# The triangular masks of a banded attention, multiplied by VectorE instead of GpSimd

### What does this kernel compute?

```python
x = _layernorm(x + attention(x))      # window of +-256 positions around each query
x = _layernorm(x + quantised_linear(x))

# attention, per query chunk of 256 positions, against 3 * 256 keys
valid = (y >= xq) & (y <= xq + 2 * w) & (kpos >= 0) & (kpos < s)
scores = jnp.where(valid[None, None], scores, -jnp.inf)
probs = jax.nn.softmax(scores, axis=-1)
ctx = jnp.einsum('bhcxy,bcyhd->bcxhd', probs, v3)
```

### What does the change do?

The multiplications by the masks leave GpSimd's walk of `ORDER` and stand, word for word, in VectorE's, at the same event `S`. VectorE therefore does them after the splits of the round before and ahead of the two differences of the round itself. The semaphore is the same.

```diff
@@ block.vector
                 e.wait_ge(s_wfp, 2 * k + 2)
                 e.tensor_tensor(s3(wfd[i][:]), s3(wft[i][:]), bc(sc), op=ALU.mult).then_inc(s_wfd, 1)
+            elif kind == "S" and masked(ev[1]):
+                g = ev[1]
+                e.wait_ge(s_exp, g + 1)
+                for st in range(2):
+                    r = step_of(2 * g + st)[2]
+                    if r not in (0, 1, 4):
+                        continue
+                    c0, n, m0 = {0: (0, 256, 0), 1: (128, 128, 0), 4: (0, 128, 128)}[r]
+                    p = pf[g % 2][:].rearrange("p (h q) -> p h q", h=2)[
+                        :, :, st * 256 + c0:st * 256 + c0 + n]
+                    m = mask[:, m0:m0 + n].unsqueeze(1).broadcast_to([128, 2, n])
+                    ins = e.tensor_tensor(p, p, m, op=ALU.mult)
+                ins.then_inc(s_mask, 1)
             elif kind == "P":
@@ block.gpsimd
-            elif kind == "S" and masked(ev[1]):
...
-                ins.then_inc(s_mask, 1)
```

More of the change, by code:

```diff
@@ L339, in build_nc @@
     s_bias = sem("bias_step")
+    s_mask = sem("probs_masked")
     s_p = sem("probs_split")
@@ L357, in build_nc @@
     s_xtl = sem("xt_lo")
-    s_mask = sem("probs_masked")
     s_wfp = sem("wf_rounded")
```

### Where does the old version spend its time?

The page is one execution under the profiler, slowest core; times in us unless marked ns, Lnnn a source line. Parts: engine busy times, 40 slices in busy tenths (PEclk is TensorE's granted clock), DMA queues, the critical chain, the costliest instruction groups (busy, mean ns, idle before and its releaser), DMA issues.

```text
span 1480.9 us, 30501 instructions; the slowest of 8 cores (1475.0 to 1480.9 us)
## 1 busy us (share of the span) xinstructions
PE 1318.7 (89%) x11904; PEld 831.6 (56%) x11904; DVE 753.0 (51%) x1044; ACT 708.3 (48%) x1046; POOL 325.1 (22%) x260
## 2 busy tenths in 40 slices
PE   3876799999999999999999999965668989999976
PEld 2554567767757767667766766654423444444432
DVE  2577744334433334443333434445466767686771
ACT  2322155455555555555555556677423443434342
POOL 0134321212211212212122112232322313131210
PEclk8999899999999999999999999999789999999988
DMA  8242220001000001010000000035420221201001
GB/s 259 96 125 58 65 76 26 9 30 41 23 30 23 9 30 40 23 30 8 26 27 9 12 9 12 13 115 181 129 75 29 72 86 57 81 34 43 29 15 43
DMA packets 74735, 77.72 MB, mean 52 GB/s; under 512 B 21600, under 2 KB 59744, under 8 KB 74336
## 3 DMA queue, kind: packets, MB, share of 16 engines
q1 hardware_dynamic: 74592, 75.76, 17.0%
HBM read 54.77 MB, written 20.97 MB: 51 GB/s over the span
## 4 chain that ended last, share of the span: by engine, by line
PE 57%; DVE 16%; issue 10%; ACT 9%; POOL 4%; SPq 1%; DMA 1%; DVEq 1%; ACTq 0%; POOLq 0%
PE pv L495 10%; PE pj L422 8%; PE pj L423 8%; PE pj L424 8%; PE sps L468 6%; PE pj L437 3%; PE pj L439 3%; PE pj L438 3%; DVE eq L877 3%; POOL pf L938 2%; PE pj L399 2%; ACT pf L658 1%; PE pff L566 1%; PE pff L567 1%; PE pff L568 1%
## 5 line engine op out<-in xcount | busy, mean ns | idle before, releaser
L742 DVE TENSOR_TENSOR pl<-pf,ph 128x1024 bf16<-128x1024 f32 x160 | 202.6, 1283 | 274.1 <-ACT ph L614 272.0
L938 POOL TENSOR_TENSOR pf<-pf,mask 128x256 f32<-128x256 f32 (+1 forms) x192 | 186.3, 992 | 680.2 <-ACT pf L658 680.2
L614 ACT ACTIVATE ph<-pf 128x1024 bf16<-128x1024 f32 x160 | 165.6, 1054 | 84.0 <-POOL pf L938 83.9
L658 ACT ACTIVATE pf<-sps,killb 128x1024 f32<-128x1024 f32 (+2 forms) x232 | 179.6, 846 | 2.3 <-PE sps L468 2.0
L437 PE MATMUL pj<-wv_hi,xh 128*128 128x256 bf16 x528 | 144.8, 274 | 0.0
L438 PE MATMUL pj<-wv_lo,xh 128*128 128x256 bf16 x528 | 144.5, 274 | 0.0
L439 PE MATMUL pj<-wv_hi,xl 128*128 128x256 bf16 x528 | 144.5, 274 | 0.0
L566 PE MATMUL pff<-wf_hi,xth 128*128 128x512 bf16 x256 | 100.7, 393 | 39.8 <-DVE xtl L890 36.0
L495 PE MATMUL pv<-ph,va 128*64 128x256 bf16 (+1 forms) x1152 | 105.7, 263 | 31.6 <-DVE pl L742 23.2
L422 PE MATMUL pj<-xh,wk_hi 128*128 128x512 bf16 x296 | 113.1, 382 | 2.0 <-DVE xl L742 2.0
L423 PE MATMUL pj<-xl,wk_hi 128*128 128x512 bf16 x296 | 112.6, 380 | 0.0
(11 more groups left out here) (153 smaller groups left out, 2519.2 us busy)
## 6 DMA issues: line engine op xcount, KB each, us to landing
xst<-xt SPq DMA_DIRECT2D x20, 512.0 KB, 8.9
xr<-xq SPq DMA_DIRECT2D x16, 512.0 KB, 4.6
out<-ot SPq DMA_DIRECT2D x16, 512.0 KB, 2.8
raw<-wk SPq DMA_DIRECT2D x8, 512.0 KB, 3.5
raw<-wvt SPq DMA_DIRECT2D x8, 512.0 KB, 4.8
wfraw<-wf SPq DMA_DIRECT2D x16, 256.0 KB, 3.4
raw<-wq SPq DMA_DIRECT2D x8, 512.0 KB, 3.7
ctx_scr_hi<-cst_hi SPq DMA_DIRECT2D x64, 64.0 KB, 1.5
```

The lines of the kernel that those rows point to most:

```text
L614: return e.activation(dst, src, AF.Identity, bias=bias, scale=1.0)
L658: ins = e.activation(dst[:, :, p0:p0 + n], src[:, :, p0:p0 + n], AF.Exp, bias=killb[:, key:key + 1], scale=1.0)
L742: sub = lambda o, a, b: e.tensor_tensor(o, a, b, op=ALU.subtract)
L938: ins = e.tensor_tensor(p, p, m, op=ALU.mult)
```

### What were the times without the change?

| | |
|---|---|
| time, median of 3 runs | 1482.66 us (1482.12 to 1485.39) |
| the profiled execution's own time | 1482.49 us |
| its span on the slowest core | 1480.9 us |
| TensorE (PE) busy | 1318.7 us, 89% |
| VectorE (DVE) busy | 753.0 us, 51% |
| ScalarE (ACT) busy | 708.3 us, 48% |
| GpSimd (POOL) busy | 325.1 us, 22% |

### Did it help?

Change in run time: -1.0%.

The changed kernel takes 1468.02 us (median of 4 runs, 1467.53 to 1468.63) against 1482.86 us for the kernel before (median of 4 runs), 14.8 us less; the ratio is 0.9898, with a 95% interval of 0.9883 to 0.9914. The profiled execution took 1468.63 us, with a span of 1467.1 us on its slowest core.

A forecast was written before the change was run, and what follows sets the result against it. TensorE was taken to bound most of the attention stage, and a chain through GpSimd's masks the last head pair. Gains of 8.5, 1 (differences) and 1 us (filled rounds) sum to 10.5: 1482.66 - 10.5 = 1472.2 us, between 1467 and 1479.

The forecast's parts named there:

- last head pair: Ten unfilled rounds, 978 to 1056 us: mask waits fall from 1.05 to at most 0.2 us a round, 8.5 us gained.
- output stage: The stage behind the last head pair: should only start earlier, with no gain of its own.
- main mechanism: In each round's chain: VectorE masks faster than GpSimd, during ScalarE's second-group exponential, before any difference is ready, displacing nothing.
- filled rounds: Attention rounds filled by projection chunks, TensorE-bound: a faster mask only shortens rare bank waits, 1 us gained.
- larger group: TensorE's rare waits for a bank that VectorE splits late, 3.3 us in the largest group, which faster masks can shorten.
- term of 1 us for quicker differences: Last pair's chain: differences a little quicker without GpSimd beside them, about 1 us gained.
- The rival: VectorE's masks hold up splits freeing TensorE's banks: 9 us lost, half the gain gone, about 1486 us; chance of slower 0.04.
- The masks were estimated: On VectorE: 0.65 us for a mask of 512, 0.37 us for one of 256, about 90 us in all.

### Why was the prediction right, and where its terms were off?

The forecast was a gain of 10.5 us: 9.5 in the rounds of the last head pair, 1 in the rounds before, which projections fill, and none in the output stage. The gain was 14.8 us. The direction and the main mechanism held: VectorE's multiplications are shorter and hide behind the second exponential. The main cause of the gain is that the probabilities come through their masks about 1 us earlier in a round; ScalarE's wait for masks fell from 83.9 to 7.7 us. That counts in two places where it meets a wait, 6.5 us in the filled rounds and 5.6 us in the last pair (median core); the rest lies in the output stage. That the sum came out near is in part luck, as the terms missed in both directions.

- The filled rounds were put at 1 us of gain and gave 6.5 us, 774.0 to 767.5. This is the step that failed most. The trace of the kernel before had six waits of 0.82 us of TensorE for a bank, the memory that it writes a chunk's products to (3.3 us in four, 1.6 us in two); only the larger group was read, and it was taken as something to be shortened a little. All six were a value chunk's split queued behind two differences that the masks had delayed, and each cost 1.07 us of idle weight loads, 6.4 us together. With GpSimd's masks left alone and that one split taken ahead of the second difference the filled rounds took 768.1 us.
- The last head pair was put at 9.5 us and gave 5.6 us (94.7 to 89.1), 3.8 to 8.2 us by core. The forecast held the rest of the kernel fixed, and that step failed. GpSimd, free earlier, began its bias additions beside the last rounds, where two masks took 2.7 us instead of 1.1 and two differences 5.9 us instead of 2.4; and on seven of eight cores ScalarE waited 1.3 to 4.1 us for a store behind the weights' loads, which it did on none before. With the additions held back until the last difference the pair took 84.1 us, and with the two large loads moved as well 82.1 us, 12.6 us less than before. In this last kernel the masks do what was forecast: ScalarE's waits for them in the last pair are 1.0 us, where they were 10.9 us before and 2.0 to 4.1 us in the changed kernel. In the kernel before, the same additions had cost the last two differences 5.42 - 2.36 = 3.1 us; without that, if all of it lay on the path, the masks' own share of the 12.6 us is an estimated 9.5 us, the size of the forecast. The term of 1 us for quicker differences held too: four of them had run beside GpSimd's masks, at 1.38 to 1.45 us instead of 1.22, 0.8 us together.
- The output stage was expected to start earlier and no more; it took 414.8 instead of 418.4 us in the median core, 416.6 instead of 418.8 us in the slowest. What differs in the records is the granted clock. The kernel before has two of its tile periods at 0.92 in mid-stage on core 3 where the changed kernel has 1.00 on core 6, one of its quickest (stretches of 21.9 us; before, then after):

```profile
1200.60:1222.50 21.90, 19.85 (x95) 0.92 0.15 49
...
1266.30:1288.20 21.90, 19.84 (x97) 0.92 0.08 28
```

```profile
1185.10:1207.00 21.90, 20.08 (x97) 1.00 0.14 49
...
1250.80:1272.70 21.90, 20.08 (x104) 1.00 0.17 57
```

  Five cores of the changed kernel have no such dip (413.4 to 414.8 us) and three, the slowest core among them, have one late in the stage (416.4 to 416.6 us); before, five cores have two and three have one. Over the other kernels the stage took 415.8 to 419.9 us in the median core, so these 2 to 4 us are within what it varies by from kernel to kernel. Why the dips fell less often in this one was not tried and stays open.
- The rival, VectorE's masks holding up the splits that free the banks, did not happen. It was near, though: with GpSimd multiplying tiles of 128x256 at the same events, 254.3 us in all, VectorE's masks took 0.73 instead of 0.52 us, its differences 1.53 instead of 1.24 us, TensorE's six bank waits came back, and the kernel was 1496.3 against 1498.1 us, its filled rounds 774.3 us. So the gain needs a GpSimd that is idle beside VectorE or nearly so, which the forecast had priced at 1 us of quicker differences and nothing more.
- The masks were estimated at 0.65 and 0.37 us, about 90 us in all; the page has 94.3 us, with 0.69 us for a mask of 512 elements and 0.42 us (median) for one of 256.

The Trainium skill, in "VectorE: DVE Perf Modes" under "The TRN2 errata — SBUF-src ops pay a fixed extra latency per instruction", gives (N + 151) / 0.96 ns for an fp32 `tensor_tensor` addition of N elements a partition. An estimate by it for N = 256 is 0.424 us; the trace agrees, with a median of 0.421 us for the multiplications. The Trainium skill, in "GPSIMD Engine Reference" under "Elementwise — side-by-side cycle accounting", has an fp32 addition of 2048 elements 1.96 times as long on GpSimd as on VectorE; here it is 0.73 against 0.42 us for a multiplication of 256 elements, 1.7 times, and the measurement decides.

### What carries over to other kernels?

Before an operation is moved off an engine, list what that engine does next and what it will run beside: here GpSimd's freed time went straight into additions that slowed VectorE, which had taken the masks over, and holding them back gave 5.0 us. Short waits of the bottleneck engine that recur at one place in the schedule should be counted one by one and followed back through the in-order queue they end in; six waits of 0.8 us were worth more than their sum, and exchanging two instructions removed them without any engine becoming faster. An operation in a chain is worth moving for its latency even when the receiving engine is the busier one, as long as it falls into that engine's waiting time and the engine that gave it up does not work beside it.

### What did the runs show of the hardware?

- VectorE and GpSimd slow each other when both work on SBUF, the memory that holds the tiles. GpSimd's 128x256 multiplications (results in bf16) took 0.86 us in the median beside VectorE's masks and differences and 0.73 us where they were the masks themselves; VectorE's 128x1024 differences took 1.22 us undisturbed, 1.44 us beside a GpSimd mask, and 2.1 to 3.4 us each beside GpSimd's 128x1024 additions. With those additions later and the loads unmoved they were back at 1.22 us, so it was GpSimd and not the loads. The Trainium skill, in "SBUF — State Buffer" under "Who interferes with whom", says that a VectorE instruction with two SBUF inputs contends with a GpSimd instruction that reads SBUF, and that DMA doesn't contend with a compute engine; the traces agree with both.
- A small store issued on the queue of two 2 MB loads held ScalarE up by 4.07 us through its buffer; with the loads on another queue, and 10 us later, by nothing. The kernel before issues the loads on the store's queue, some 6 us later in the last pair than the changed kernel, and has no such wait on any core, so the time of issue may be enough to remove it. The Trainium skill, in "DMA: Bandwidth & Descriptors" under "Queues, rings and completion order", has each queue's descriptors consumed in ring order and the engines taking turns between queues; the trace agrees, with the reservation on the time of issue.
- TensorE's cost of a late bank was larger than the wait that the profile names: 1.07 us of idle weight loads for 0.82 us of wait.
